# Phase 1 of a retention layer with every turn on TensorE, one load order, a shorter tail, and large single weight transfers

**Profiler page.** How to read it: one execution, slowest core, us unless ns; L and a number is a source line. 1 busy time by engine, 2 the same in 40 slices (tenths; PEclk the granted TensorE clock), 3 DMA queues, 4 the chain that set the end, 5 groups by cost and what they waited for, 6 DMA issues and landing times.

```text
span 432.5 us, 7219 instructions; the slowest of 8 cores (421.3 to 432.5 us)
## 1 busy us (share of the span) xinstructions
PE 321.9 (74%) x2554; PEld 159.4 (37%) x2554; DVE 242.0 (56%) x495; ACT 139.7 (32%) x220; POOL 53.5 (12%) x103
## 2 busy tenths in 40 slices
PE   0041069999279999769999999999477799799352
PEld 0030035444035544225544455445233344245130
DVE  0433135648226578624577644794788878838623
ACT  1664115004033301134400044114203677645740
POOL 8930000001001112101100102000100000000000
PEclk9999999999859999869999999999779999979865
DMA  7999999998998568997452955452502226974543
GB/s 149 243 155 206 245 162 197 188 111 110 126 199 142 87 95 89 88 194 115 44 89 28 145 83 156 127 147 88 204 2 49 51 49 189 174 230 130 165 184 145
DMA packets 63457, 58.16 MB, mean 134 GB/s; under 512 B 46591, under 2 KB 46847, under 8 KB 63424
## 3 DMA queue, kind: packets, MB, share of 16 engines
q0 software_dynamic: 16000, 29.76, 43.1%
q1 hardware_dynamic: 46992, 27.30, 28.1%
q10 hardware_dynamic: 432, 0.66, 0.7%
HBM read 60.20 MB, written 8.39 MB: 159 GB/s over the span
## 4 chain that ended last, share of the span: by engine, by line
PE 46%; DMA 21%; DVE 16%; issue 6%; ACT 6%; POOL 2%; SPq 1%; DVEq 0%; ACTq 0%; POOLq 0%
PE ps_a L691 19%; DMA wq_sb<-wq 11%; PE ps_a L682 11%; DMA kfm<-kt 8%; ACT qf L511 4%; PE ps_b L710 2%; PE psY L738 2%; PE ps_a L799 2%; DVE lst L235 2%; PE psY L729 2%; DVE xa L424 2%; POOL ybf L536 2%; DVE lst L236 2%; PE psM L649 2%; DMA hT<-hn 2%
## 5 line engine op out<-in xcount | busy, mean ns | idle before, releaser
L339 DVE TENSOR_TENSOR st<-ps_b,kb_sb 128x512 bf16<-128x512 f32 x64 | 41.1, 684 | 53.0 <-PE ps_b L710 53.0
L691 PE MATMUL ps_a<-wv_sb,hT 128*128 128x512 bf16 x256 | 66.9, 409 | 0.0
L682 PE MATMUL ps_a<-hT,wq_sb 128*128 128x512 bf16 x256 | 59.8, 387 | 5.2 <-DMA wq_sb<-wq 3.1
L691 PE MATMUL ps_a<-wk_sb,hT 128*128 128x512 bf16 x256 | 56.6, 379 | 0.1
L536 POOL DMA_DIRECT2D ybf<-wm x48 | 25.5, 555 | 181.7 <-PE ps_a L691 156.8
L484 ACT CAST vt<-ps_a 128x512 bf16<-128x512 f32 x32 | 18.7, 584 | 82.6 <-PE ps_a L691 82.6
L319 DVE SCALAR_TENSOR_TENSOR qf<-ps_a,kf_sb,tabq 128x512 bf16<-128x512 f32 x32 | 23.9, 748 | 26.8 <-PE ps_a L682 26.8
L682 PEld LDWEIGHTS ps_a<-hT,wq_sb 128*128 128x128 bf16 x256 | 24.8, 99 | 35.6 <-issue 9.3
L450 ACT ACTIVATE sd<-mv,kf_sb 128x1 f32<-128x1 f32 x32 | 9.5, 300 | 86.8 <-DVE mv L238 84.1
L691 PEld LDWEIGHTS ps_a<-wk_sb,hT 128*128 128x128 bf16 x256 | 24.7, 98 | 30.0 <-issue 1.0
L691 PEld LDWEIGHTS ps_a<-wv_sb,hT 128*128 128x128 bf16 x256 | 23.7, 102 | 29.5 <-issue 6.3
(11 more groups left out here) (100 smaller groups left out, 356.1 us busy)
## 6 DMA issues: line engine op xcount, KB each, us to landing
ybf<-wm POOLq DMA_DIRECT2D x48, 256.0 KB, 11.0
xa<-x SPq DMA_DIRECT2D x16, 512.0 KB, 10.9
xa<-x POOLq DMA_DIRECT2D x8, 512.0 KB, 6.6
out<-xa SPq DMA_DIRECT2D x8, 512.0 KB, 2.8
wq_sb<-wq POOLq DMA_DIRECT2D x8, 256.0 KB, 52.2
wk_sb<-wk POOLq DMA_DIRECT2D x8, 256.0 KB, 57.3
wv_sb<-wv POOLq DMA_DIRECT2D x8, 256.0 KB, 67.6
wq_sb<-wo POOLq DMA_DIRECT2D x8, 256.0 KB, 4.0
```

The source lines that it names most:

```text
L339: done(v.tensor_mul(st[c % 2][:, 1024 * gg + 512 * rnd:1024 * gg + 512 * (rnd + 1)], ps_b[:, 512 * gg:512 * (gg + 1)], mask), ("S", c, rnd))
L682: mm = t.matmul(ps, wq[:, 1024 * h + 128 * dc:1024 * h + 128 * (dc + 1)], hT[c % 3][:, 512 * dc:512 * (dc + 1)], start=(dc == 0), stop=(dc ...
L691: mm = t.matmul(ps, hT[c // 4 % 3][:, 512 * dc + 128 * i:512 * dc + 128 * (i + 1)], w[:, 4096 * h + 512 * dc:4096 * h + 512 * (dc + 1)], s ...
```

**Timings so far.**

| what | value |
|---|---|
| time, median of 2 runs | 439.83 us (435.59 to 444.08) |
| the profiled execution: its time, its span | 434.06 us, 432.5 us (cores 421.3 to 432.5) |
| busy: TensorE, VectorE, ScalarE | 321.9 us (74%), 242.0 us (56%), 139.7 us (32%) |
| first Q block starts | 59.19 us |
| first K block starts | 92.20 us |
| moved by DMA in the first five slices of 10.8 us | 149, 243, 155, 206, 245 GB/s |
| size of one transfer: `wm` piece, `wq` piece, `x` chunk | 256.0 KB, 256.0 KB, 512.0 KB |
| the software queue (all casting loads) | 16000 packets, 29.76 MB, 43.1% of 16 engines' span |

**Reference program.**

```python
mod = (_silu(c) @ wmod).reshape(B, 6, 1, -1)
sa, ca, ga, sb, cb, gb = (mod[:, i] for i in range(6))
ga = (2 * (ga >= 0) - 1) * maximum(abs(ga), 0.25)      # gb likewise
h = layernorm(x) * (1 + ca) + sa
q, k, v = h @ W_q.T, h @ W_k.T, h @ W_v.T              # 16 heads of 64
decay = where(t >= s, gamma[head] ** (t - s), 0)
y = einsum(einsum(q, k) * decay / sqrt(64), v)         # retention, no softmax
yn = groupnorm(y over time and head channels) * gn_weight + gn_bias
x = x + ga * (yn @ W_o.T)
h = layernorm(x) * (1 + cb) + sb
s = h @ Win + bin                                      # 64 channels
g = einsum(relu(s[..., None] * W1 + b1), W2) + b2      # 16 inner per channel
x = x + gb * (g @ Wout + bout)
```

**Patch.**

- Chunks 8 to 15 and all 16 chunks of K are turned on TensorE (8 transposes each) into the PSUM tile `psM`, which ScalarE copies out. `psM` also holds the modulation slices, so each use waits until the one before it has been read (`psm_free`).
- Only chunks 0 to 3 are normalized ahead of the first Q block; chunks 4 to 7 follow during Q blocks 3 to 7. Their loads stand in GpSimd's queue between the pieces of `wq`; SyncE loads chunks 0 to 3 and 8 to 15. ScalarE's decay table comes after the first four chunks.
- A modulation slice is one transfer (rows of 16 KB instead of 4 KB), each half of `wk` and `wv` one, and `wo` one (rows of 32 KB). The slices 4 to 11 are loaded as soon as their buffer is free and used at other blocks.
- In the tail the last two chunks are turned on TensorE and go through the feed-forward part one by one; output tiles 10, 12 and 14 use `ps_a` beside `psY`. The statistics of chunks 12 and 13 are taken two blocks before the end of phase 1.

```diff
-MOD_AT = {k: 28 + 5 * (k - 4) for k in range(4, 12)}
+MOD_AT = {4: 26, 5: 29, 6: 33, 7: 37, 8: 50, 9: 53, 10: 58, 11: 61}
-NORM_AT = {1: 7}
+NORM_AT = {3 + i: 4 + i for i in range(4)}
+HTURN_AT = {5: (4,), 6: (5,), 7: (6, 7)}
+HTURN_AT.update({POS["k", 4 * (g - 2), 0] + 3 + 2 * i: (4 * g + i,) for g in (2, 3) for i in range(4)})
+KTURN_AT = {POS["k", c, 1] + 1: c for c in range(NCH)}
-AFFINE_AT = {6: (1, 0, 4), 7: (1, 4, 8)}
+AFFINE_AT = {7: (1, 0, 8)}
+GN_LAST_AT = {93: (0, 4, 12, 14), 94: (4, 8, 12, 14)}
...
+            def turned_k(c):                      # ScalarE
+                if c >= 4:
+                    sc.wait_ge(S["t_S"], 2 * (c - 4) + 2)
+                sc.wait_ge(S["t_kT"], c + 1)
+                sc.copy(kfm[c % 4][:], psM[:].bitcast(BF16)).then_inc(S["a_kT"], 1)
...
+            def wm_load(k):                       # GpSimd
+                g.dma_start(stage(k), wm_d[k, :, :]).then_inc(S[f"s_wm{k}"], 16)
             for k in range(4):
-                for i in range(4):
-                    wm_piece(k, i)
+                wm_load(k)
             for j in range(8):
                 g.dma_start(wq[:, 1024 * j:1024 * (j + 1)],
                             wq_d[:, 1024 * j:1024 * (j + 1)]).then_inc(S[f"s_wq{j}"], 16)
+                if j >= 4:
+                    g.wait_ge(S["a_hn"], j - 3)
+                    g.dma_start(xa[j - 4][:], x_d[128 * j:128 * (j + 1), :]).then_inc(
+                        S[f"s_xq{j - 4}"], 16)
...
-            def k_turn(c):                        # SyncE
-                s.wait_ge(S["d_seq"], vm[("blk", POS["k", c, 1])])
-                if c >= 4:
-                    s.wait_ge(S["t_S"], 2 * (c - 4) + 2)
-                s.dma_start_transpose(kfm[c % 4][:].rearrange("p (d t) -> p d t", d=8),
-                                      kt[c % 4][:]).then_inc(S[f"s_kT{c % 4}"], 16)
-            for c in range(12):
+            for c in range(4):
                 x_load(c)
-            for c in range(NCH):
-                k_turn(c)
-                if c < 8:
-                    h_turn(8 + c)
-                if c < 4:
-                    x_load(12 + c)
+            s.dma_start(iota_sb, io_d[:, :]).then_inc(S["s_io"], 16)
+            for c in range(8, NCH):
+                x_load(c)
...
+            def psm_free(hs, ks, mods):           # TensorE
+                t.wait_ge(S["a_hT"], hs)
+                if ks:
+                    t.wait_ge(S["a_kT"], ks)
+                if mods > 4:
+                    t.wait_ge(S["d_seq"], vm[("mod", mods - 1)])
+            def turn_k(c):
+                t.wait_ge(S["d_seq"], vm[("blk", POS["k", c, 1])])
+                for dc in range(8):
+                    mm = t.transpose(psM[:].bitcast(BF16)[:, 128 * dc:128 * (dc + 1)],
+                                     kt[c % 4][:, 128 * dc:128 * (dc + 1)], ident)
+                mm.then_inc(S["t_kT"], 1)
...
+            turn_2(14)                            # TensorE, the tail
+            ffn_out(10)
+            ffn_in1(14)
+            turn_2(15)
+            ffn_mid(6)
+            ffn_out(11)
+            ffn_in1(15)
+            ffn_mid1(14)
+            ffn_out(12)
+            ffn_out(13)
+            ffn_mid1(15)
+            ffn_out(14)
+            ffn_out(15)
```

More of the change, by code:

```diff
@@ L189, in ps_t, with ps_o, ps_s @@
     def ps_t(c):
+        if c >= 8:
+            return psM[:].bitcast(BF16)
         ps = ps_b if c % 4 < 2 else psY
         return ps[:].bitcast(BF16)[:, 1024 * (c % 2):1024 * (c % 2 + 1)]
+    def ps_o(t):
+        return ps_a[:] if t >= 10 and t % 2 == 0 else psY[:]
+    def ps_s(t):
+        return ps_b[:, 512:640] if t == 14 else psKV[:, 0:128]
     def h2T(pr):
@@ L205, in build_nc @@
         + [f"s_x{i}" for i in range(4)]
-        + [f"s_hT{i}" for i in range(4)]
-        + [f"s_kT{i}" for i in range(4)]
+        + [f"s_xq{i}" for i in range(4)]
         + [f"s_xr{i}" for i in range(12)]
@@ L248, in ln_a @@
             def ln_a(c):
-                v.wait_ge(S[f"s_x{c % 4}"], 16 * (c // 4 + 1))
+                if c // 4 == 1:
+                    v.wait_ge(S[f"s_xq{c % 4}"], 16)
+                else:
+                    v.wait_ge(S[f"s_x{c % 4}"], 16 * max(1, c // 4))
                 ln_stats(c, xa[c % 4])
@@ L285, in gn_stats @@
             def gn_stats(j, lo, hi, slot):
-                done(v.bn_stats(gst[:, 30 * j + 6 * slot:30 * j + 6 * slot + 6], yj(j, lo, hi)))
-            v.wait_ge(S["s_cst"], 48)
+                done(v.bn_stats(gst[:, 36 * j + 6 * slot:36 * j + 6 * slot + 6], yj(j, lo, hi)))
+            done(v.memset(epst[:], EPS), "eps")
+            v.wait_ge(S["a_sil"], 1)
+            done(v.tensor_copy(silb[:], silf[:]), "silb")
+            for c in range(4):
+                ln_a(c)
+                if c >= 1:
+                    ln_scale(c - 1)
+            ln_scale(3)
             v.wait_ge(S["s_small"], 16)
+            v.wait_ge(S["s_kb"], 16)
+            v.wait_ge(S["s_kf"], 16)
             for i in range(2):
@@ L355, in _ @@
                     gn_stats(j, 4 * g, 4 * g + 4, g)
-                if n == 66:
+                if n in GN_LAST_AT:
+                    j0, j1, lo, hi = GN_LAST_AT[n]
+                    v.wait_ge(S["a_y"], hi)
+                    for j in range(j0, j1):
+                        gn_stats(j, lo, hi, 3)
+                if n == 63:
                     settle()
@@ L418, in _, with out_add @@
             gn_apply(1)
[L419 to L426, removed]
+            def out_add(t):
+                v.wait_ge(S["t_o"], t + 1)
+                done(v.tensor_add(xr(t), ps_o(t), xr(t)), ("out", t))
+            for t in range(NCH):
+                v.wait_ge(S[f"s_xr{t % 12}"], 16 * (t // 12 + 1))
+                v.wait_ge(S["t_A"], t + 1)
+                ps = ps_a if t % 2 == 0 else ps_b
+                done(v.tensor_add(xr(t), ps[:], xr(t)), ("x2", t))
+                settle()
+                ln_stats(16 + t, xr(t))
                 if t >= 6:
[L428 to L431, removed]
+                    out_add(t - 6)
+                ln_scale(16 + t)
                 if t in (1, 3):
                     gn_apply(2 + t // 2)
+            for t in range(10, NCH):
+                out_add(t)
         @blk.scalar
         def _(sc):
-            sc.dma_start(kb_sb[:], kb_d[:, :]).then_inc(S["s_cst"], 16)
-            sc.dma_start(kf_sb[:], kf_d[:, :]).then_inc(S["s_cst"], 16)
-            sc.dma_start(iota_sb, io_d[:, :]).then_inc(S["s_cst"], 16)
+            sc.dma_start(kb_sb[:], kb_d[:, :]).then_inc(S["s_kb"], 16)
+            sc.dma_start(kf_sb[:], kf_d[:, :]).then_inc(S["s_kf"], 16)
             sc.wait_ge(S["s_small"], 16)
             sc.activation(silf[:], sm_sb[:, I_C:I_C + 8], AF.Silu).then_inc(S["a_sil"], 1)
[L442 to L446, removed]
             def ln_sd(c):
@@ L462, in turned @@
             def turned(c):
-                sc.wait_ge(S["t_tr"], c + 1)
-                sc.copy(hT[c // 4][:].rearrange("p (d t) -> p d t", d=8)[
+                if c >= 12:
+                    sc.wait_ge(S["t_blk"], POS["v", 3, 1] + 1)
+                sc.wait_ge(S["t_hT"], c + 1)
+                sc.copy(hT[c // 4 % 3][:].rearrange("p (d t) -> p d t", d=8)[
                             :, :, 128 * (c % 4):128 * (c % 4 + 1)],
                         ps_t(c).rearrange("p (d t) -> p d t", d=8)).then_inc(S["a_hT"], 1)
+            def turned_k(c):
[3 more added lines that the diff above has]
+                sc.copy(kfm[c % 4][:], psM[:].bitcast(BF16)).then_inc(S["a_kT"], 1)
+            sc.wait_ge(S["d_seq"], vm["eps"])
             ln_sd(0)
-            for c in range(1, 7):
+            for c in range(1, 4):
                 ln_sd(c)
@@ L473, in _ @@
                     turned(c - 2)
-            ln_apply(6)
-            turned(5)
-            turned(6)
+            ln_apply(3)
+            turned(2)
+            turned(3)
+            sc.wait_ge(S["s_kf"], 16)
+            sc.wait_ge(S["s_io"], 16)
+            for j in range(8):
+                e = sc.activation(tabq[:, 512 * j:512 * (j + 1)], iota_sb, AF.Exp, bias=0.0,
+                                  scale=kf_sb[:, K_LNG + j:K_LNG + j + 1])
+            e.then_inc(S["a_tab"], 1)
             for n in range(NBLK + 1):
@@ L489, in _ @@
                     ln_apply(SCALE_AT[n])
-                    if SCALE_AT[n] == 7:
-                        turned(7)
+                for c in HTURN_AT.get(n, ()):
+                    turned(c)
                 if n in MIX_AT:
@@ L501, in _, with ln2_apply, relu @@
             sc.activation(gr[:], gv[:], AF.Sqrt, bias=eps, scale=1.0).then_inc(S["a_gn"], 1)
-            for t in range(NCH + 4):
-                if t >= 4 and t % 2 == 0 and t // 2 - 2 < 8:
-                    p = t // 2 - 2
+            def ln2_apply(t):
+                sc.wait_ge(S["d_seq"], vm[("rho", 16 + t)])
+                if t >= 2:
+                    sc.wait_ge(S[f"s_h2{(t - 2) % 8}"], 16 * ((t - 2) // 8 + 1))
+                else:
```

(141 more changed lines are left out.)

96 lines of the change are left out of this document (36 added, 60 removed).

**Predicted.** Three stretches, each with its own bound: the start by DMA, phase 1 by TensorE's waits and slow clocks, the tail by stretched output additions. 14 + 3 + 7 = 24 us gained, so about 416 us, range 402 to 430.

**Effect.** Change in run time: -1.2%.

The changed kernel takes 429.83 us (median of 11 runs), the kernel before, beside it, 436.73 us. The ratio is 0.9881 with a 95% interval of 0.9841 to 0.9921: faster by 1.2%, some 5 us, where 24 us had been forecast. The ratio compares the means of the executions in the faster of the chip's two states (435.55 and 430.37 us), as it does in the experiments, so it is not quite that of the medians. The profiled execution has a span of 427.2 us on its slowest core (cores 424.7 to 427.2).

The account below looks back on a forecast made before the run.

Parts of the forecast that it names:

- 14 in the start: Before the first Q block, at 59.19 us: fewer loads must land first, some 7 MB instead of 11.8 MB; gain 14 us.
- 3 in phase 1: Phase 1: 17.0 us of waits for turned K and 6 us of slow clock go, turns and copy waits come; gain about 3 us.
- 7 in the tail: End of the kernel: 6 us from TensorE transposes, smaller pieces and a second PSUM tile, plus 1 us from earlier statistics.
- The estimate of 35 to 40 us for the loads: Before the first Q block: some 7 MB of weights, x and constants must land, 35 to 40 us at the same rate.
- The step that failed first: Q blocks: wq and chunks 4 to 7 arrive at the pace of the blocks, so the start is given 14 us.
- The step that failed worst: Phase 1: 24 turns on TensorE cost about 15 us, waits for ScalarE's copy from one shared PSUM tile 5 us.
- the forecast wait for the shared tile: Phase 1: ScalarE's 1.0 us copies are mostly hidden, but one shared PSUM tile makes TensorE wait 5 us.
- the DMA waits for turned K: Phase 1: TensorE's 17.0 us of waits for turned K go away.
- The tail, forecast 6 us: Output additions stretched over 9.5 us at the end: transposing on TensorE, smaller pieces and a second PSUM tile save 6 us.
- The 1 us for the earlier group norm statistics: Counted with the tail: taking the statistics earlier saves 1 us.
- The strongest way to the other side: Every new turn exposed at about 2 us: 48 us in against 23 out, about 444 us; over 2% slower had chance 0.05.

**Why the prediction was right about start and tail and wrong about the sum.**

**Main cause.** The change was forecast to gain 24 us (14 in the start, 3 in phase 1, 7 in the tail), over 5%, and gained 1.2%, because turning the late chunks of x (8 to 15) on TensorE put their whole chain of normalization in TensorE's path. With only these eight turns given back to transposing DMAs, the turns of K and all else left as changed, the ratio to the kernel before went from 0.988 to 0.947 (410.82 us), and the output projection started 19.6 us earlier. In core 0 of the changed kernel the eight turns take 4.9 us, and TensorE waits 6.0 us for their normalized chunks and, in turns of K, 8.9 us until ScalarE has copied turned x out of the shared PSUM tile, 19.8 us together; with DMA turns these are gone and one wait of 3.0 us is new. Some turns and blocks behind these waits also ran at half the clock (a turn of 1.01 us instead of 0.61, at a granted clock of 0.50). That edit takes away the turns, both kinds of waits and 8 us of ScalarE's copies at once. How much a second PSUM tile for x, or another order of work in ScalarE, would have brought by itself was not run.

**The start, forecast 14 us: right, and then lost.** The first Q block comes 14.7 us earlier. DMA is its bound, as forecast, but the last to land is the fourth chunk of x and not the modulation weights: its statistics start at 33.9 us, beside the long rows of the weights. With rows of 4 KB they start 13 us earlier, and then the modulation weights are last and the first Q block is 3.5 us later. The estimate of 35 to 40 us for the loads meant 19 to 24 us of gain; that only 14 were taken was an allowance that no number gave, so part of the agreement is luck.

**The step that failed first** was that the start's 14 us were carried into the sum because `wq` and chunks 4 to 7 "arrive at the pace of the blocks". Data arriving in time is not data normalized in time. From the first Q to the first K block the kernel before needs 33.1 us and the changed one 43.4, so 10.3 of the 14.7 us are given back. In core 0 of the changed kernel TensorE waits 6.5 us ahead of the four turns of chunks 4 to 7 inside that stretch, and 1.8 us more for the copied and scaled result ahead of the next Q block, behind which the clock is 0.50 for 3.6 us; the longest three of these waits:

```profile
58.60 0.61 PE L715 MATMUL ps_b<-kb_sb,hn 128*128 128x128 bf16 x8 [3.03 <-ACT hn L475]
...
65.26 0.61 PE L715 MATMUL psY<-kb_sb,hn 128*128 128x128 bf16 x8 [1.81 <-ACT hn L475]
...
69.81 16.25 PE L745 MATMUL ps_a<-hT,wq_sb 128*128 128x512 bf16 x64 [1.77 <-DVE hT L275]
```

With the same chunks normalized one or two blocks earlier, 2.6 us of the stretch came back; that the rest is this chain too is read from the waits, and no run took it back.

**The step that failed worst** was the price of turning on TensorE: about 15 us for 24 turns and 5 us of waits for one shared PSUM tile, so that phase 1 would gain about 3 us. The transposes were priced well: 16 turns of K and 8 of x took 14.6 us, and leaving 12 turns of K out moved the output projection by 6.4 us, close to 12 x 0.61 us. The waits were mis-sized, 16.7 us ahead of those 24 turns (slowest core) instead of 5. Of these, 9.2 us are the forecast wait for the shared tile, nearly twice its price, because ScalarE's copy of turned x stands behind the square root for the next chunk and so behind VectorE's statistics. The other 7.5 us, the wait for the normalized chunk itself, the sum had put at nothing: statistics, square root, scale, apply, turn and copy of a chunk of x pass between three engines that each work in order. From the first Q block to the output projection phase 1 got 16.6 us longer (256.2 to 272.8; 10.3 of it before the first K block) instead of 3 shorter, although the DMA waits for turned K, 17.0 us, went away as forecast. With the turns of x by DMA it is 253.9 us, 2.3 us shorter than before. That this is near the forecast 3 is chance: it is 10.4 us lost before the first K block and 12.8 us won behind it, with 16 turns on TensorE instead of 24.

**The tail, forecast 6 us: right.** It shrank from 31.2 to 25.1 us, and with the old tail put back the changed kernel is level with the kernel before (437.69 us, ratio 1.0024). Since the rest of the change nets to nothing, the tail is the whole measured gain. The 1 us for the earlier group norm statistics did not appear: from the last V block to the output projection it is 11.4 us before and 11.7 after.

**The strongest way to the other side** was that each of the 24 turns stands exposed with its copy, 2 us each. For the turns of x that is about what happened (19.6 us for 8); for those of K it was wrong.

**What to carry to other kernels.**

Moving a transpose from a DMA queue to TensorE takes a loose dependency and makes it an in-order one: SyncE's queue can wait for a late producer while TensorE goes on, but when the turn stands in TensorE's own program, all that follows it waits as well (14.9 us in core 0). Ask of each such move not only how long the instruction takes but how early its input is ready where it will stand; here K, ready one block before, cost only about its 0.61 us per turn, and x, at the end of a chain over VectorE and ScalarE, cost about 2.4 us per turn, with the waits of K's turns for the tile that x still held. An earlier start is worth only what the next stretch can take up, so give the milestones at both ends of a stretch before adding its gain to the sum.

**What was not expected of the hardware.**

Transfers with long rows slow those with short rows beside them by much: the fourth 512 KB chunk of x (rows of 4 KB) was there 13 us later when the modulation weights came as single transfers with rows of 16 KB instead of four with rows of 4 KB, with the bytes ahead of the first Q block the same. And an earlier arrival can be lost twice: with the turns of x by DMA and chunks 4 to 7 normalized earlier, 3.1 us won at the first K block were gone by the output projection. Most of that loss, 2.5 us, is one wait of 5.5 us in place of 3.0: the transposing DMA that ScalarE waited for was issued 2.1 us earlier and took 10.5 us instead of 8.0, while the weights were landing.
